# Scatters of blocks 3 to 7 spread over the next batch's first pass, and the row count of a block made one woven step later

## The chip, the cores and the metric

One NeuronCore of a Trainium2 chip runs the whole program. The metric is the device time of one execution in microseconds (us). TensorE is called PE, its weight load PEld, VectorE DVE, ScalarE ACT, GpSimd POOL, and SyncE, which here only issues DMAs, SP.

## The reference, cut to what matters

Two batches of 4096 rows of 256 numbers go through a gated attention unit, and then all 8192 rows go through a mixture of 32 experts, of which each row takes four. Each expert takes at most 1280 rows, in the order of the rows, and that is why the routing counts rows:

```python
qk, v = silu(x @ Wqk.T + bqk), silu(x @ Wv.T + bv)      # first pass: heads, scores, and a sum over all rows
lin_kv = einsum('bgnd,bgne->bde', lin_k, v) / n          # needs every row of the batch
out = gate * (quad_out + lin_out) @ Wo.T + bo            # second pass
x = x + layernorm(ln(out))                               # then a layer norm and the routing:
logits = xf @ wg.T                                       # 32 experts, the best 4 of the best 4 groups
pos = (cumsum(one_hot(idx)) * one_hot(idx)).sum(-1) - 1  # place of a row in its expert's queue
dest = where(pos < 1280, idx * 1280 + pos, none)         # slot of a row; buf[dest] = row
y = zeros.at[buf_tok].add(experts(buf))                  # and a shared expert for every row
```

## The kernel before, in words

**Blocks and passes.** The rows are cut into 16 blocks of 512, eight to a batch; a block is named by g, 0 to 15, and by m = g mod 8 within its batch. A batch has a first pass (`step_a`: norm, heads, scores, values, and the running sum `add_kv`, which needs all its blocks) and a second pass (`step_b`: gate, mix, output product, norms). Behind the second pass a block has four more stages: its norms, the routing logits, the choice of experts, and its slots. They lag by up to four steps (`LAG`). The last four blocks of batch 0 therefore finish in the first four steps of batch 1's first pass. These are the **woven steps** 8 to 11 (`step_both`): step g does the first pass of block g and the routing of block g - 4. Steps 12 to 15 are plain `step_a`. All engines meet (`meet`) at the end of each pass.

**Order.** Each engine has its own program, a queue written out by hand; semaphores tie them together. There is no scheduler: what stands behind a waiting instruction on its engine waits too.

**The pieces of a woven step g.** On PE in this order: `turn_x(g+1)` (eight transposes, L1501), `turn_xf(g-4)` (eight transposes, L1651, which wait for norm 3 of that block on ACT), `add_kv(g-1)` (L1520), `turn_heads(g)` (L1531), `logits(g-4)` (L1661, which wait for the slots of the block before), `queries(g+1)` (L1509, L1511), `values(g)` (L1539, L1541), `score_products(g)` (L1548), and last `count(g-4)` (L1685 to L1688), eleven small matmuls that count how many rows chose each expert. `count` waits for `hit`, the chosen experts, which DVE makes (L1215). On DVE: the statistics of three blocks, `q_and_k` (begins at L1087), the routing of block g-4 as far as its logits go, a wait for ACT's square roots, which stand behind the values on ACT, then `rotate(g+1)`, `experts` (ends in `hit`), `scores`, `weights`, and last `slots(g-4)` (L1246 to L1260), which reads what `count` wrote and makes the slots `dsti`. On POOL: `normalise(g+2)` (L509), `heads(g+1)` (L519, L524), `weigh_rows` (L551), and a scatter.

**The scatters.** `scatter(b, half)` is eight indirect DMAs of 128 rows each (L498), which carry the rows of block b to their slots in `xe_d`; POOL issues them. Before the change both halves of block 3 stand in the last step of batch 0's second pass, the halves of block 4 in steps 9 and 10, of block 5 in steps 11 and 12, of block 6 in steps 13 and 14, and of block 7 in the first two steps of batch 1's second pass. Step 15 has none.

**Step 12** is the first plain step behind the weave; the end of the pass is `add_kv(15)`, two copies on ACT, one instruction on DVE (`last_a`), and SP's load of the first block of the second pass, which waits for the last store of the values (L328, `store_v`).

Of the kernel before, what the change touches and what calls it, by code (L numbers as in the profile page):

```python
# [8 lines left out]
def build_program(nc, x, wqk_t, wv_t, wg_t, wo_t, ln1_w, ln1_b, bqk, bg, bv, bo, ln2_w, ln2_b,  # L9
# [13 lines left out]
    TB = BLK // P  # L23
# [33 lines left out]
    with ctx:  # L57
# [431 lines left out]
        def _(pool):  # L489
# [42 lines left out]
            def step_a(g, m):  # L532
                if m < NB - 2:
                    normalise(g + 2)
                if m < NB - 1:
                    heads(g + 1)
                if g == NB + 4:
                    scatter(5, 1)
                if g == NB + 5:
                    scatter(6, 0)  # L540
                if g == NB + 6:
                    scatter(6, 1)

            def last_a(b):
                pass
# [11 lines left out]
            def step_b(g, m, on):  # L557
                if on[1]:
                    weigh_rows(g - 1)
                if g == NB - 2:  # L560
                    normalise(NB)
                if g == NB - 1:
                    heads(NB)
                    normalise(NB + 1)
                if on[4]:
                    scatter(g - 4, 0)
                if g == NB + 0:
                    scatter(7, 0)
                if g == NB + 1:
                    scatter(7, 1)  # L570
                if on[4]:
                    scatter(g - 4, 1)

            def step_both(g, m, on):
                step_a(g, m)
                if on[1]:
                    weigh_rows(g - 1)
                if m == 1:
                    scatter(4, 0)
                if m == 2:  # L580
                    scatter(4, 1)
                if m == 3:
                    scatter(5, 0)

            def step_tail(g, m, on, sh):
                if on[1]:
# [390 lines left out]
        def _(dve):  # L977
# [138 lines left out]
                rotate(0)  # L1116

            def step_a(g, m):
                q_and_k(g)
                q_low(g)  # L1120
                if m < NB - 3:
                    x_stats(g + 3)
                if m < NB - 1:
                    rotate(g + 1)
                scores(g)
                if m < NB - 3:
                    x_scale(g + 3)
# [227 lines left out]
            def step_both(g, m, on):  # L1355
                routing = Own(dve, o_rt, (g - 4) * 10)
                if on[2]:
                    add_bias(g - 2)
                    stats_2(g - 2)
                if on[3]:  # L1360
                    stats_3(g - 3)
                if on[1]:
                    stats_1(g - 1)
                q_and_k(g)
                q_low(g)
                less_max(g - 4, routing, 2, 0)
                groups(g - 4, routing)
                if on[3]:
                    scales(0, g)
                x_stats(g + 3)  # L1370
                rotate(g + 1)
                experts(routing)
                scores(g)
                weights(g - 4)
                if on[2]:
                    add_x(g - 2, on[3])
                x_scale(g + 3)
                slots(g - 4, 2, TB * E)

            def step_tail(g, m, on, sh):  # L1380
                routing = Own(dve, o_rt, (g - 4) * 10)
# [89 lines left out]
        def _(pe):  # L1471
# [84 lines left out]
            def step_a(g, m):  # L1556
                if m < NB - 1:
                    turn_x(g + 1, 5)
                if m > 0:
                    add_kv(g - 1)  # L1560
                turn_heads(g, m)
                if m < NB - 1:
                    queries(g + 1, 5)
# [155 lines left out]
            def step_both(g, m, on):  # L1719
# [5 lines left out]
                    pe.wait_ge(a_v, g * TB)  # L1725
                turn_xf(g - 4, 0)
                if m > 0:
                    add_kv(g - 1)
                turn_heads(g, m)
                pe.wait_ge(d_rec, g - 4)  # L1730
                logits(g - 4, 2, 0)
                queries(g + 1, 5)
                values(g, m)
                score_products(g)
                count(g - 4, 2, TB * E)

            def step_tail(g, m, on, sh):
                if m == NB:
# [125 lines left out]
```

## Time and profile before

| | us |
|---|---|
| three runs, median (lowest to highest) | 1865.61 (1865.35 to 1868.85) |
| the profiled execution, its own time | 1868.7 |
| its span in the trace | 1866.9 |
| PE busy | 1609.8 (86%) |
| DVE busy | 997.6 (53%) |
| ACT busy | 917.1 (49%) |
| POOL busy | 966.2 (52%) |

The page follows the chain of work that ended last: 76% of the span is PE, 9% DVE, 6% ACT, 3% DMA, 2% POOL. Time is counted from the span's start: the first pass of batch 0 runs to 199 us, its second pass to about 406, the woven steps to about 532, the plain steps to 602, the second pass of batch 1 from 605. The experts fill the rest. A row of the timeline has the start, the length, the engine, the line and operation with its tiles, and in brackets how long the engine sat idle before it and what released it. Rows of equal instructions are merged, and matmuls overlap a little, so that the time a piece takes is best read from its start to the start of the next.

### The profile page before, as it was taken

How to read it: one execution, taken by the hardware profiler on the slowest of the kernel's cores; microseconds unless marked ns; L12 is line 12 of the kernel's file. 1: busy time of each engine (PE TensorE's matmuls, PEld its weight loads, DVE VectorE, ACT ScalarE, POOL GpSimd, SP SyncE). 2: the span in 40 equal slices, each digit the busy share in tenths (PEclk: the TensorE clock that was granted, in tenths of full speed). 3: DMA queues.
4: the chain of work that ended last, by engine and by line, in shares of the span. 5: the costliest groups of instructions: out<-in, count | busy, mean ns of one | idle time of the engine just before them, and what ended most of it. 6: DMA issues, size and time to landing. Idle time of an engine off the chain costs nothing.

```text
span 1866.9 us, 30368 instructions
## 1 busy us (share of the span) xinstructions
PE 1609.8 (86%) x11005; PEld 1396.5 (75%) x11005; DVE 997.6 (53%) x3036; ACT 917.1 (49%) x1693; POOL 966.2 (52%) x730
## 2 busy tenths in 40 slices
PE   3799999957599999868984999999999999999930
PEld 2555577644354677668984999999999999999930
DVE  3544146866653148865651555555555555555547
ACT  1343146544432256645641555555555555555545
POOL 0442012775466224743344577677777777777630
PEclk7799999968799999988996999999999999999975
DMA  3232324533434334534434566776687756667556
GB/s 116 83 132 91 141 91 169 202 135 131 149 142 154 147 128 146 181 122 154 140 123 143 145 148 158 173 181 150 163 179 183 172 160 152 164 160 165 120 143 248
DMA packets 176373, 279.14 MB, mean 150 GB/s; under 512 B 38460, under 2 KB 123880, under 8 KB 170590
## 3 DMA queue, kind: packets, MB, share of 16 engines
q1 hardware_dynamic: 107664, 194.96, 31.4%
q0 software_dynamic: 63168, 73.94, 18.8%
q10 hardware_dynamic: 5392, 8.29, 1.6%
q8 instruction: 89, 1.46, 0.3%
q14 instruction: 60, 0.48, 0.1%
HBM read 144.47 MB, written 186.52 MB: 177 GB/s over the span
## 4 chain that ended last, share of the span: by engine, by line
PE 76%; DVE 9%; ACT 6%; DMA 3%; POOL 2%; issue 2%; SPq 0%; POOLq 0%; ACTq 0%; DVEq 0%
PE bank L1490 13%; PE bank L1492 13%; PE bank L1491 13%; PE bank L1541 6%; PE bank L1629 5%; PE bank L1674 5%; PE bank L1574 4%; PE bank L1520 3%; PE bank L1642 3%; ACT yt L971 2%; PE bank L1511 2%; PE bank L1661 1%; DVE x2r L1454 1%; DVE st L1036 1%; PE bank L1531 1%
## 5 line engine op out<-in xcount | busy, mean ns | idle before, releaser
L632 POOL DMA_INDIRECT y_d<-eo,sx x320 | 503.2, 1572 | 241.8 <-ACT eo L929 129.0
L1490 PE MATMUL bank<-eh,wh 128*128 128x256 f32 x1536 | 454.7, 296 | 0.6 <-DVE el L1142 0.6
L1492 PE MATMUL bank<-eh,wl 128*128 128x256 f32 x1536 | 439.1, 286 | 0.0
L1491 PE MATMUL bank<-el,wh 128*128 128x256 f32 x1536 | 438.8, 286 | 0.0
L498 POOL DMA_INDIRECT xe_d<-row,dsti x256 | 266.2, 1040 | 178.3 <-issue 72.4
L1490 PEld LDWEIGHTS bank<-eh,wh 128*128 128x128 f32 x1536 | 298.9, 195 | 1.0 <-DVE el L1142 1.0
L1491 PEld LDWEIGHTS bank<-el,wh 128*128 128x128 f32 x1536 | 299.2, 195 | 0.0
L1492 PEld LDWEIGHTS bank<-eh,wl 128*128 128x128 f32 x1536 | 298.4, 194 | 0.0
L1147 DVE TENSOR_TENSOR hf<-bank,sa 128x512 f32<-128x512 f32 x192 | 132.2, 689 | 187.3 <-ACT sa L736 187.3
L736 ACT ACTIVATE sa<-bank 128x512 f32<-128x512 f32 x192 | 114.6, 597 | 225.0 <-PE bank L1492 225.0
L1490 PE MATMUL bank<-wh,hh 128*128 128x256 f32 x768 | 217.6, 283 | 3.1 <-DVE hl L1152 3.1
L1492 PE MATMUL bank<-wh,hl 128*128 128x256 f32 x768 | 217.4, 283 | 0.0
L1491 PE MATMUL bank<-wl,hh 128*128 128x256 f32 x768 | 217.3, 283 | 0.0
L741 ACT ACTIVATE hh<-hf 128x512 fp32r<-128x512 f32 x192 | 121.3, 632 | 170.2 <-DVE hf L1147 170.2
L1152 DVE TENSOR_TENSOR hl<-hf,hh 128x512 fp32r<-128x512 f32 x192 | 133.1, 693 | 134.0 <-ACT hh L741 134.0
L1142 DVE TENSOR_TENSOR el<-bank,eh 128x512 fp32r<-128x512 f32 x192 | 132.3, 689 | 126.9 <-ACT eh L731 126.7
L551 POOL TENSOR_TENSOR yb<-yb,w2b 128x1024 f32<-128x1024 f32 x16 | 37.8, 2362 | 241.4 <-ACT yb L779 241.3
L1490 PEld LDWEIGHTS bank<-wh,hh 128*128 128x128 f32 x768 | 147.7, 192 | 3.5 <-DVE hl L1152 3.5
L1491 PEld LDWEIGHTS bank<-wl,hh 128*128 128x128 f32 x768 | 147.5, 192 | 0.0
L1492 PEld LDWEIGHTS bank<-wh,hl 128*128 128x128 f32 x768 | 147.4, 192 | 0.0
L731 ACT ACTIVATE eh<-bank 128x512 fp32r<-128x512 f32 x192 | 114.2, 595 | 39.0 <-PE bank L1574 39.0
L929 ACT ACTIVATE eo<-bank,sx 128x256 f32<-128x256 f32 x320 | 131.7, 462 | 1.8 <-PE bank L1492 1.8
(200 smaller groups left out, 2897.4 us busy)
## 6 DMA issues: line engine op xcount, KB each, us to landing
xg<-xe_d SPq DMA_DIRECT2D x160, 289.0 KB, 3.1
wld<-in_w SPq DMA_DIRECT2D x96, 256.0 KB, 4.7
vt_d<-vt SPq DMA_DIRECT2D x16, 1024.0 KB, 3.9
vt<-vt_d SPq DMA_DIRECT2D x16, 1024.0 KB, 7.2
xa<-in_x SPq DMA_DIRECT2D x16, 512.0 KB, 4.0
xt_d<-xt SPq DMA_DIRECT2D x16, 512.0 KB, 3.3
xt<-xt_d SPq DMA_DIRECT2D x16, 512.0 KB, 5.8
xb<-in_x SPq DMA_DIRECT2D x16, 512.0 KB, 5.5
```

The costliest lines, as they stand in the source:

```text
L498: pool.indirect_dma_start(xe_d, bass.IndirectOffsetOnAxis(ap=dsti[q][:, j:j + 1], axis=0), rowb[q][:, j // TOPK, :], None, bounds_check=NS ...
L632: pool.indirect_dma_start(y_d, bass.IndirectOffsetOnAxis(ap=sx[buf][:, t, 0:1], axis=0), eo[buf][:, t, :], None, bounds_check=NT - 1, oob_ ...
L731: nc.scalar.activation(eh[q][:, :, :], bank[bk][:, :].rearrange("p (k n) -> p k n", k=KD), ACT.Copy) \
L736: nc.scalar.activation(sa[q][:, :, :], bank[bk][:, :].rearrange("p (k n) -> p k n", k=KD), ACT.Silu) \
L741: nc.scalar.activation(hh[q][:, :, :], hf[q][:, :, :], ACT.Copy).then_inc(a_hh, 1)
L929: ins = nc.scalar.activation(eo[buf][:, t, :], bank[6 + c % 2][:, t * D:(t + 1) * D], ACT.Copy, scale=sx[buf][:, t, 1:2].bitcast(F32))
L1142: nc.vector.tensor_tensor(el[q][:, :, :], bank[bk][:, :].rearrange("p (k n) -> p k n", k=KD), eh[q][:, :, :].bitcast(F32), ALU.subtract).t ...
L1147: nc.vector.tensor_tensor(hf[q][:, :, :], bank[bk][:, :].rearrange("p (k n) -> p k n", k=KD), sa[q][:, :, :], ALU.mult).then_inc(d_hf, 1)
L1152: nc.vector.tensor_tensor(hl[q][:, :, :], hf[q][:, :, :], hh[q][:, :, :].bitcast(F32), ALU.subtract) \
L1490: nc.tensor.matmul(dst_, ah, bh, start=start, stop=False, **kw)
L1491: nc.tensor.matmul(dst_, ah, bl, start=False, stop=False, **kw)
L1492: return nc.tensor.matmul(dst_, al, bh, start=False, stop=stop, **kw)
```

## The change

The count of a block moves from the end of its woven step to the next step, behind `turn_x`, `turn_xf` (and, in step 12, behind `add_kv`), and DVE's `slots` moves with it, to just before `q_and_k` of the next step. In the woven steps `queries` now stands ahead of `logits`. The scatters of blocks 3 to 6 take one half in each of the steps 8 to 15, and both halves of block 7 stand in the first step of the second pass.

```diff
@@ POOL
             def step_a(g, m):
                 if m < NB - 2:
                     normalise(g + 2)
                 if m < NB - 1:
                     heads(g + 1)
-                if g == NB + 4:
-                    scatter(5, 1)
-                if g == NB + 5:
-                    scatter(6, 0)
-                if g == NB + 6:
-                    scatter(6, 1)
+                if g >= NB:
+                    scatter(3 + m // 2, m % 2)
...
             def step_b(g, m, on):
-                if on[4]:
+                if on[4] and g != NB - 1:
                     scatter(g - 4, 0)
-                if g == NB + 0:
-                    scatter(7, 0)
-                if g == NB + 1:
-                    scatter(7, 1)
-                if on[4]:
                     scatter(g - 4, 1)
+                if g == NB:
+                    scatter(NB - 1, 0)
+                    scatter(NB - 1, 1)
 
             def step_both(g, m, on):
-                step_a(g, m)
+                normalise(g + 2)
+                heads(g + 1)
                 if on[1]:
                     weigh_rows(g - 1)
-                if m == 1:
-                    scatter(4, 0)
-                if m == 2:
-                    scatter(4, 1)
-                if m == 3:
-                    scatter(5, 0)
+                scatter(3 + m // 2, m % 2)
@@ DVE
             def step_a(g, m):
+                if g == NB + LAG:
+                    slots(NB - 1, 2, TB * E)
                 q_and_k(g)
...
                     stats_1(g - 1)
+                if m > 0:
+                    slots(g - 5, 2, TB * E)
                 q_and_k(g)
...
                 x_scale(g + 3)
-                slots(g - 4, 2, TB * E)
@@ PE
                     add_kv(g - 1)
+                if g == NB + LAG:
+                    count(NB - 1, 2, TB * E)
                 turn_heads(g, m)
...
                 turn_xf(g - 4, 0)
                 if m > 0:
+                    count(g - 5, 2, TB * E)
                     add_kv(g - 1)
                 turn_heads(g, m)
+                queries(g + 1, 5)
                 pe.wait_ge(d_rec, g - 4)
                 logits(g - 4, 2, 0)
-                queries(g + 1, 5)
                 values(g, m)
                 score_products(g)
-                count(g - 4, 2, TB * E)
```

**PE, seam between steps 8 and 9.** The tiles are `hit` (chosen experts), `xn` and `row` (rows to be transposed), `vt` and `hr` (values and heads), `xft` (routing input). Before, from the last rows of `count` to the logits:

```order
L1687 MATMUL bank<-hit,ones_b 128x32 x3
L1688 MATMUL bank<-hit,tri 128x32
L1501 MATMUL bank<-cst,xn 128x128 x8
L1651 MATMUL bank<-cst,row 128x128 x8
L1520 MATMUL bank<-vt,hr 64x512 x4
L1531 MATMUL bank<-cst,hr 128x128 x8
L1661 MATMUL bank<-wr,xft 128x32 x8
```

After, first from the score products to the first rows of `count`, then from its last rows on:

```order
L1541 MATMUL bank<-qqt,kkt 128x128 x4
L1494 MATMUL bank<-cst,xn 128x128 x8
L1646 MATMUL bank<-cst,row 128x128 x8
L1680 MATMUL bank<-hit_was,ones_b 128x32
L1683 MATMUL bank<-hit,tri 128x32
```

```order
L1682 MATMUL bank<-hit,ones_b 128x32 x3
L1683 MATMUL bank<-hit,tri 128x32
L1513 MATMUL bank<-vt,hr 64x512 x4
L1524 MATMUL bank<-cst,hr 128x128 x8
L1502 MATMUL bank<-qb_f,ones_r 128x64
```

The count, which waits for `hit`, has come to stand behind the two sets of transposes and right ahead of `add_kv`, and behind `turn_heads` the queries (L1502) stand where the logits stood.

**DVE, seam between steps 8 and 9.** `slot`, `top_s` and `dsti` belong to the slots, `yb` and `st` to the statistics of other blocks, `qqt` begins `q_and_k(9)`. Before:

```order
L1048 SCALAR_TENSOR_TENSOR nm_a<-mv_a,rs_a 128x4
L1246 SCALAR_TENSOR_TENSOR slot<-bank,cst 128x128
L1249 TENSOR_TENSOR slot<-slot,bank 128x128
L1250 TENSOR_TENSOR hit_all<-hit_all,hsum 128x32
L1252 CAST hit_was<-hit_all 128x32
L1253 TENSOR_TENSOR slot<-slot,hit 128x128
L1255 MEMSET gate_cell 128x1
L1257 MAX top_s<-slot 128x8 x4
L1260 TENSOR_SCALAR dsti<-top_s 128x16
L1285 TENSOR_TENSOR yb<-yb,b2b 128x1024
```

After, where the statistics end:

```order
L1031 BN_AGGR mv_b<-st 128x2 x4
L1238 SCALAR_TENSOR_TENSOR slot<-bank,cst 128x128
L1241 TENSOR_TENSOR slot<-slot,bank 128x128
L1242 TENSOR_TENSOR hit_all<-hit_all,hsum 128x32
L1244 CAST hit_was<-hit_all 128x32
L1245 TENSOR_TENSOR slot<-slot,hit 128x128
L1247 MEMSET gate_cell 128x1
L1249 MAX top_s<-slot 128x8 x4
L1252 TENSOR_SCALAR dsti<-top_s 128x16
L1077 COPY qqt<-bank 64x512
```

The slots have moved past the statistics of the next step; everything from `hit` to `q_and_k` is the same set of instructions in another order.

**POOL, steps 13 to 15 and the start of the second pass** (with the numbers of the buffers: row_1 is block 5, row_2 block 6, row_3 block 7). Before:

```order
L498 DMA xe_d<-row_2,dsti2 40960x289 x8
L519 TENSOR_TENSOR hd<-u,gam 128x1024
L524 TENSOR_TENSOR hd<-hd,bet 128x1024
L498 DMA xe_d<-row_2,dsti2 40960x289 x8
L498 DMA xe_d<-row_3,dsti3 40960x289 x8
L551 TENSOR_TENSOR yb<-yb,w2b 128x1024
L498 DMA xe_d<-row_3,dsti3 40960x289 x8
```

After:

```order
L498 DMA xe_d<-row_1,dsti1 40960x289 x8
L519 TENSOR_TENSOR hd<-u,gam 128x1024
L524 TENSOR_TENSOR hd<-hd,bet 128x1024
L498 DMA xe_d<-row_2,dsti2 40960x289 x16
L498 DMA xe_d<-row_3,dsti3 40960x289 x16
L547 TENSOR_TENSOR yb<-yb,w2b 128x1024 x4
```

Eight more DMAs stand between the last `heads` and the meeting at the end of the pass (the second eight of row_2), and sixteen behind it.

## Rows read from the trace of the kernel before

**Rows 1.** Busy time by stretch: length, PE, PEld, DVE, ACT, POOL, clock, DMA, GB/s.
```profile
443.00:476.00 33.00, 22.22 (x127) 14.79 (x128) 25.88 (x101) 15.47 (x27) 17.65 (x15) 0.81 0.43 148
```

**Rows 2.** Waits between 80 and 700 us: waiter, releaser, total us, times, longest.
```profile
PE bank L1685 <- DVE hit L1215: 34.3, 5, 10.3
```

**Rows 3.** Timeline of step 8, ACT and PE: start, us, line, tiles, idle before.
```profile
412.11 1.06 ACT L677 ACTIVATE xt<-bank 128x512 f32<-128x512 f32 x2
...
414.25 2.44 PE L1661 MATMUL bank<-wr,xft 128*128 128x32 f32 x16 [2.66 <-issue]
416.51 0.67 PE L1509 MATMUL bank<-qb_f,ones_r 128*128 128x64 f32 x2
...
421.63 0.77 PE L1539 MATMUL bank<-vb_r,ones_r 128*128 128x512 f32 x1
```

**Rows 4.** Busy time by stretch within step 8, columns as in Rows 1.
```profile
416.00:418.00 2.00, 2.00 (x11) 2.00 (x11) 1.96 (x11) 0.07 (x1) 1.52 (x2) 0.50 0.37 141
```

**Rows 5.** Timeline around step 9, DVE and PE.
```profile
442.80 0.23 DVE L1215 TENSOR_SCALAR hit<-mr_e 128x128 bf16<-128x128 f32 x1
...
451.73 1.97 PE L1661 MATMUL bank<-wr,xft 128*128 128x32 f32 x16 [0.37 <-DVE dsti L1260]
...
453.53 0.41 PE L1509 MATMUL bank<-qb_f,ones_r 128*128 128x64 f32 x2
...
456.21 0.48 PE L1539 MATMUL bank<-vb_r,ones_r 128*128 128x512 f32 x1
...
456.27 0.65 DVE L1087 COPY qqt<-bank 64x512 f32<-64x512 f32 x1
```

**Rows 6.** Timeline around step 10, DVE and PE.
```profile
475.37 0.23 DVE L1215 TENSOR_SCALAR hit<-mr_e 128x128 bf16<-128x128 f32 x1
...
476.05 1.95 PE L1501 MATMUL bank<-cst,xn 128*128 128x128 f32 x8
...
479.63 4.00 PE L1520 MATMUL bank<-vt,hr 128*64 128x512 f32 x8
...
484.25 0.68 DVE L1087 COPY qqt<-bank 64x512 f32<-64x512 f32 x1
...
488.87 0.48 PE L1539 MATMUL bank<-vb_r,ones_r 128*128 128x512 f32 x1
```

**Rows 7.** Timeline of steps 11 to 13, DVE and PE.
```profile
508.01 0.23 DVE L1215 TENSOR_SCALAR hit<-mr_e 128x128 bf16<-128x128 f32 x1
...
520.62 0.48 PE L1539 MATMUL bank<-vb_r,ones_r 128*128 128x512 f32 x1
...
528.59 1.16 PE L1548 MATMUL bank<-qqt,kkt 64*128 64x128 f32 x8
...
538.01 1.10 PE L1531 MATMUL bank<-cst,hr 128*128 128x128 f32 x8
...
550.59 1.09 PE L1501 MATMUL bank<-cst,xn 128*128 128x128 f32 x8
551.62 3.65 PE L1520 MATMUL bank<-vt,hr 128*64 128x512 f32 x8
555.19 1.09 PE L1531 MATMUL bank<-cst,hr 128*128 128x128 f32 x8
```

**Rows 8.** Timeline of POOL and SP; DMA issues of two short stretches (KB, us to landing).
```profile
503.53 2.67 POOL L498 DMA_INDIRECT xe_d<-row,dsti  x1 [0.30 <-issue]
...
542.24 2.35 POOL L519 TENSOR_TENSOR hd<-u,gam 128x1024 f32<-128x1024 f32 x1 [2.43 <-ACT u L685]
...
605.00 0.97 POOL L498 DMA_INDIRECT xe_d<-row,dsti  x1 [12.89 <-DVEq L246]
...
602.15 0.32 SPq L345 DMA_DIRECT2D xt<-xt_d  x1
...
vt_d<-vt SPq DMA_DIRECT2D x1, 1024.0 KB, 6.1
...
vt_d<-vt SPq DMA_DIRECT2D x1, 1024.0 KB, 3.8
```

## The prediction

> **What bounds the kernel now.** I read first the page's chain of work: it is PE nearly throughout, so only a place where PE waits can give time back. Then I read the busy time by stretch and the waits. In a woven step PE does 22.2 us of work in 33 us, at a mean clock of 0.81 [rows 1]. The longest wait there is `count` for `hit`: 34.3 us in all, 10.3 at the longest [rows 2]. It comes about as a loop: the values of step g end on PE, ACT's roots stand behind them, DVE's statistics, `rotate` and `experts` behind the roots, `hit` behind these, and PE stands at the count. The timeline then says what PE does when `hit` has come. Before, that is count, two sets of transposes, `add_kv`, `turn_heads`, logits, queries, and then the values, which close the loop. So a woven step is worth what lies between `hit` and the values: 456.21 - 443.03 = 13.2 us in step 9 [rows 5], 488.87 - 475.60 = 13.3 in step 10 [rows 6], 520.62 - 508.24 = 12.4 in step 11 [rows 7] (`hit` is taken at its end). Work that moves out of this stretch into PE's wait is gained, if DVE does not become the later one.
>
> **The change part by part.** All instructions stay; only places change.
>
> Step 8: the queries need `xt`, which ACT has at 412.11 + 1.06 = 413.17; the logits, which stood first, began at 414.25 after a gap of 2.66 [rows 3]. PE goes on 1.1 us earlier, and the logits' input is there before the queries end. Bounds: -1.1, and -3.5 if the shorter gap also spares the half-speed clock that followed (0.50, [rows 4]), with which the queries took 5.12 from 416.51 to 421.63 against 2.68 from 453.53 to 456.21 [rows 3, 5]. I take **-1.1**, the part that needs no clock.
>
> Step 9: DVE now does the statistics of two blocks ahead of the slots. Between `hit` and `q_and_k` the instructions are the same, so the slots end where `q_and_k(9)` began: 456.27 - 443.03 = 13.24 us after `hit` [rows 5]. Behind them the logits wait (that wait stood there before too, but was over after 0.37), take 453.53 - 451.73 = 1.8, and the values begin at 15.0 instead of 13.2: **+1.9**, a loss. The count's wait now holds `add_kv`, the heads, queries and all behind them, but these had stood behind it before as well. PE has a second wait in this step: count 0.45 (475.60 to 476.05, [rows 6]), `add_kv` 3.57, `turn_heads` 1.1 [rows 7], queries 2.68 make 7.8, so PE stands idle for some 5 us before the logits, and the clock may fall again. Nothing in the trace shows the logits or values behind such a gap; the nearest row is the stretch behind the 10.3 us wait, where two sets of transposes took 479.63 - 476.05 = 3.58 against 2 x 1.03 and `add_kv` 4.00 against 3.57 [rows 6, 7]: 1.5 + 0.4 = 1.9 lost. From below: 0, if the clock holds. From above: logits and all four values groups at the ratio 5.12/2.68 = 1.9, which is 1.6 + 0.9 x 7.97 (528.59 - 520.62, [rows 7]) = 8.8. I take **+1.9**, the nearest row.
>
> Step 10: one statistic only. The slots end 484.25 - 475.60 = 8.65 after `hit` [rows 6]. PE needs 0.45 + 3.57 + 1.1 + 2.68 = 7.8 with a full clock, so at best DVE sets the logits and the values begin at 8.65 + 1.8 = 10.45, which is -2.8. The half-speed start, which lay on the transposes, now lies in part on `add_kv`; `turn_xf` runs inside the wait, a few us ahead. I take the 1.5 that the transposes lost: 9.3 + 1.8 = 11.1, **-2.2**. With `add_kv`, heads and queries all at half speed it would be 0.45 + 1.9 x 7.35 + 1.8 = 16.2, +2.9. Step 11 has no statistics ahead of the slots, so PE alone counts: 11.1 - 12.4 = **-1.3**; bounds 9.6 - 12.4 = -2.8 and +3.8.
>
> Seam of steps 11 and 12: from the score products to `turn_heads(12)` 538.01 - 528.59 = 9.4 [rows 7], with a wait of 1.9 and the half-speed start behind it. After, the transposes and `add_kv(11)` stand ahead of the count and cover the wait: 1.1 + 1.03 + 3.57 + 0.45 = 6.2, **-3.2**. The slots there wait some 1.5 us for the count, and `q_and_k(12)` behind them; its reader, the score products, comes only behind all four groups of values. No cost.
>
> Scatters: 64 DMAs in the woven and plain steps before, 64 now, the same one half in each of steps 9 to 14; block 3's sixteen leave the end of batch 0's second pass, where `normalise(10)` stood behind them. That frees nothing on PE, because `xn(10)` is not read until step 9's transposes; I cost it at 0. In step 9 `normalise(11)` now stands behind the first half and comes 5 us later, and so does SP's load behind it; its reader on DVE stands behind ACT's roots, and these behind the values. Step 15 gets a half that was not there. POOL sat idle for 12.89 us at the end of that pass [rows 8], and eight DMAs at 0.97 + 0.30 take 10.2: 2.7 to spare. POOL follows PE there rather than leading it (at 542.24 it had waited 2.43 for ACT), so a faster weave moves both.
>
> One of these DMAs took 2.67 under DVE's `rotate`, against 0.97 [rows 8]. The Trainium skill, "SBUF — State Buffer", section "Who interferes with whom", has this as a rule: DVE in its two-port modes keeps GpSimd from writing descriptors, and the other blocks for the whole instruction. The trace agrees for single DMAs; if all eight were held like that one, they would take 23.8 and the meeting would come 10.9 late, a sum of +7.8; but DVE's last `rotate` is over before step 15, so I stay with 10.2.
>
> What the half in step 15 does cost is traffic. The last store of the values landed in 3.8 us with no scatter beside it, while another with one took 6.1 [rows 8], and SP's load at 602.15 waited for the last one as much as for PE. Bounds 0 and +2.3; I take **+0.9**. The sixteen DMAs of block 7 fall in a stretch where POOL has nothing else but `weigh_rows`, a step later: 0.
>
> Sum: -1.1 + 1.9 + 1.9 - 2.2 - 1.3 - 3.2 + 0.9 = **-3.1 us**. With a clock that never fell, and no more gained in step 8, it would be -1.1 + 1.9 - 2.8 - 2.8 - 3.2 + 0.9 = -7.1; so the forecast holds 4.0 us of half-speed loss. The profiled execution's own time of 1868.7 would become 1865.6; it lies 3.1 over the median of the runs shown, 1865.61, which becomes **1862.5**.
>
> **The rivals.** *The clock holds through step 9's second wait.* Then that 1.9 goes, -5.0, 1860.6. For it: after the waits shown, full speed is back within some 4 us; against it: a gap of only 2.66 us in step 8 was followed by half speed [rows 3, 4].
>
> *The weave is slower, by the clock.* One long wait of PE becomes two in step 9, with `turn_xf` alone between, and in steps 10 and 11 `add_kv` follows the wait instead of the transposes. If half speed lasts through step 9's logits and values (+8.8 in place of 1.9) and through `add_kv` in the next two (0.45 + 6.8 + 1.1 + 2.68 + 1.8 = 12.8: -0.5 and +0.4), the sum is -1.1 + 1.9 + 8.8 - 0.5 + 0.4 - 3.2 + 0.9 = +7.2, 1872.8. It decides once the half-speed loss passes 7.1 + 3.7 = 10.8 us. For it: step 8, where queries and logits stayed slow; against: three restarts that were over within `add_kv`. The Trainium skill, "TensorE: Matmul & The Clock Gate", section "HAM oscillation — how this bites in real kernels", speaks for this rival: matmuls that follow each wait for data start at half rate, every time anew. The trace agrees with the half-rate start; how long it lasts differs by place.
>
> *The wait only moves.* DVE and a cold `add_kv` eat what the transposes gave: steps 10 and 11 at -0.5 and +0.4, and the rest as forecast, gives -1.1 + 3.8 - 0.5 + 0.4 - 3.2 + 0.9 = +0.3, 1865.9. That the change does not do what it says I leave out: the order of the instructions shows it.
>
> **How the numbers follow.** About 0.2% (3.7 us) is what a measurement of this kernel can tell from no change. The forecast (-3.1, within it) gets 0.44, the clock that holds (faster) 0.40, the wait that only moves (same) 0.08, the slower weave 0.08. So faster 0.40, same 0.52, slower 0.08. The range goes from the better case with nearly all of step 8's bound, -7.0, to the wait that only moves with 0.8 more of the store's bound, +1.1: 1858.6 to 1866.7; it leaves out the slower weave and the far tail of the better case.
>
> **What would show it.** After: count waits for `hit` in PE's steps 9 to 11 should lie behind `turn_xf` and be shorter than 10.3; step 9 should show a new wait of the logits for `dsti` of 3 to 5 us; from `hit` to the values about 15 to 17 us in step 9, 10.5 to 11.5 in step 10, 9.6 to 11.5 in step 11; from score products to `turn_heads(12)` about 6.2. POOL should be ready for the meeting before DVE is. The prediction is wrong if step 9 costs over 4 us, if step 10 gains nothing, or if the load at the end of the pass comes over 2 us after `add_kv`.

## The result, and the profile after

The changed kernel takes 1873.7 us (median) against 1866.8 us for the kernel before on the same chip. The ratio is 1.0036, with a 95% interval of 1.0022 to 1.0050: slower by 0.36%, some 6.7 us. One of the six executions of the changed kernel took 2183 us at a mean granted clock of 0.736, where the others had 0.928 to 0.940, and the ratio leaves it out. The forecast was 1862.5 us, and the range ended at 1866.7, so the time lies outside it and on the other side of no change.

The profiled execution of after took 1870.9 us with a span of 1869.1. On its page the chain of work differs in one place: GpSimd's sequencer (POOLq, the meeting of the engines between the passes), which had no share worth printing before, now has 2% of the span.

```profile
PE 71%; DVE 10%; ACT 7%; DMA 3%; issue 3%; POOL 3%; POOLq 2%; SPq 0%; ACTq 0%; DVEq 0%
```

The waits of the weave changed as the prediction said. The 34.3 us that PE spent at the count [rows 2] are down to 4.3, PE now waits first for the `row` of ACT (`turn_xf`, up to 6.4 in a step), and a wait of the logits for `dsti` has come up in one step. Waits of after: waiter, releaser, us in all, times, longest.

```profile
PE bank L1646 <- ACT row L769: 19.2, 3, 6.4
...
PE bank L1680 <- DVE hit L1207: 4.3, 4, 1.5
PE bank L1656 <- DVE dsti L1252: 3.3, 1, 3.3
```

**Step 9 of after**, timeline of DVE and PE. `hit` ends at 437.31; the logits wait for `dsti`, which stands behind `add_bias` and two sets of statistics; the values begin at 453.50, 16.2 us after `hit`, where it was 13.2 [rows 5].

```profile
437.08 0.23 DVE L1207 TENSOR_SCALAR hit<-mr_e 128x128 bf16<-128x128 f32 x1
443.51 1.22 DVE L1277 TENSOR_TENSOR yb<-yb,b2b 128x1024 f32<-128x1024 f32 x1
446.50 1.37 DVE L1026 BATCH_NORM_STATS2 st<-x2b 128x6 f32<-128x256 f32 x4
449.84 0.17 DVE L1252 TENSOR_SCALAR dsti<-top_s 128x16 int32<-128x16 f32 x1
...
450.07 3.62 PE L1656 MATMUL bank<-wr,xft 128*128 128x32 f32 x16 [3.27 <-DVE dsti L1252]
453.50 0.77 PE L1532 MATMUL bank<-vb_r,ones_r 128*128 128x512 f32 x1
...
463.79 1.16 PE L1541 MATMUL bank<-qqt,kkt 64*128 64x128 f32 x8
```

The granted clock there, by stretches of 4 us (length, PE busy, clock, DMA share, GB/s): the lower level (0.50) holds on behind the wait, through the logits and half of the values, so that the values group takes 463.79 - 453.50 = 10.3 us instead of 7.97 [rows 7].

```profile
446.00:450.00 4.00, 0.80 (x8) 0.75 0.91 275
450.00:454.00 4.00, 3.93 (x17) 0.50 0.64 232
454.00:458.00 4.00, 4.00 (x7) 0.50 0.39 131
458.00:462.00 4.00, 4.00 (x12) 0.97 0.11 37
```

**The end of the pass of after**, timeline of POOL, DVE and PE. POOL issues its last scatter of the pass until 595.94, DVE is done with `kvl` at 596.61, SP had issued the loads at 594.74. Then nothing runs until 606.1: DVE, POOL and PE all wait 9.5 to 11.5 us for POOL's part of the meeting (line 246, the wait on the other engines' reports). Before, POOL's idle time there was 12.89 and DVE ended it [rows 8].

```profile
594.97 0.97 POOL L498 DMA_INDIRECT xe_d<-row,dsti  x1 [0.30 <-issue]
606.95 0.97 POOL L498 DMA_INDIRECT xe_d<-row,dsti  x1 [11.01 <-issue]
...
595.93 0.68 DVE L1123 SCALAR_TENSOR_TENSOR kvl<-bank,kvd 64x512 fp32r<-64x512 f32 x1 [3.40 <-ACT kvd L711]
606.11 0.08 DVE L1155 MEMSET mv_b<- 128x24 f32 x1 [9.49 <-POOLq L246]
...
591.01 3.65 PE L1513 MATMUL bank<-vt,hr 128*64 128x512 f32 x8
606.19 3.75 PE L1624 MATMUL bank<-xt,wg 128*128 128x512 f32 x4 [11.53 <-POOLq L246]
```

It isn't the data that is late. In the busy times by stretch (PE, PEld, DVE, ACT, POOL, clock, DMA share, GB/s) the DMA engines move nothing in the last 4 us of the wait:

```profile
598.00:602.00 4.00, 0.00 (x0) 0.00 (x0) 0.00 (x0) 0.00 (x0) 0.00 (x0) 0.53 0.66 271
602.00:606.00 4.00, 0.00 (x0) 0.00 (x0) 0.00 (x0) 0.00 (x0) 0.00 (x0) 0.50 0.00 0
```

Where the time went, by the starts of PE's groups in each trace (us from one line to the next; the names are those of the code, the numbers of steps in brackets). A step 9, 10 or 11 runs from score products to score products; "mix" is the first matmul group of the second pass.

| stretch | before | after |
|---|---|---|
| turn_x(9) starts at | 406.24 | 401.52 |
| to score(8) | 25.38 | 24.38 |
| step 9 | 32.55 | 37.89 |
| step 10 | 32.67 | 30.28 |
| step 11 | 31.75 | 30.50 |
| score(11) to values(12) | 12.95 | 9.56 |
| values(12) to add_kv(15) | 56.89 | 56.88 |
| add_kv(15) to first mix | 7.15 | 15.18 |
| first to second mix | 5.09 | 5.90 |

The weave gains 2.7 us (192.19 to 189.49, the second to the seventh row) and the end of the pass loses 8.0 (the eighth row): +5.3 in all, where 6.7 was measured. The last row is not counted: it is 5.93 in a second profile of the kernel before, and 4.79 in scatter_only below, whose first mix comes just as late. Nor is the 2.7 exact, since two profiles of one kernel can differ by 5 us in the weave (below). The 4.7 us by which turn_x(9) comes earlier lie ahead of any instruction that the change moves; they are taken up below.

### The profile page after: what moved, and what is told of

Read it like the earlier page. It is cut to its first block, busy times and chain, and to the rows that moved or that the text cites. A ratio compares the mean times of both kernels' runs of the same rounds, so it can differ in the third digit from the quotient of the medians.

```text
span 1869.1 us, 30368 instructions
## 1 busy us (share of the span) xinstructions
PE 1613.3 (86%) x11005; PEld 1395.1 (75%) x11005; DVE 992.0 (53%) x3036; ACT 915.9 (49%) x1693; POOL 962.4 (51%) x730
## 4 chain that ended last, share of the span: by engine, by line
PE 71%; DVE 10%; ACT 7%; DMA 3%; issue 3%; POOL 3%; POOLq 2%; SPq 0%; ACTq 0%; DVEq 0%
PE bank L1483 13%; PE bank L1485 13%; PE bank L1484 13%; PE bank L1534 5%; PE bank L1624 5%; PE bank L1569 4%; PE bank L1669 3%; PE bank L1513 3%; PE bank L1637 2%; ACT yt L961 2%; DVE st L1026 1%; PE bank L1504 1%; POOLq L246 1%; POOL xe_d L498 1%; PE bank L1656 1%
## 5 line engine op out<-in xcount | busy, mean ns | idle before, releaser
L498 POOL DMA_INDIRECT xe_d<-row,dsti x256 | 261.5, 1022 | 177.2 <-issue 85.3
L1624 PE MATMUL bank<-xt,wg 128*128 128x512 f32 x256 | 125.9, 615 | 15.4 <-POOLq L246 11.5
```

Of the source, the lines that this page charges most:

```text
L498: pool.indirect_dma_start(xe_d, bass.IndirectOffsetOnAxis(ap=dsti[q][:, j:j + 1], axis=0), rowb[q][:, j // TOPK, :], None, bounds_check=NS ...
L1624: ins = nc.tensor.matmul(bank[c % 2][:, :], wg[:, k, c * P:(c + 1) * P], xt[g % 2][:, k, :], start=(k == 0), stop=(k == KD - 1))
```

## The experiments

Three theories stood at the start. **A:** the meeting's `drain` on POOL takes some 10 us after POOL's last scatter, and the change issues that one too near to the end. **C:** the weave lost the time. **B** is traffic alone, as the prediction had it. All ratios are to runs of the kernel before on the same chip, with 95% intervals; kernels that ran on different chips are compared by these ratios.

### The two halves of the change apart

scatter_only is the kernel before with GpSimd's part of the change alone (all its lines that call `scatter`, of which the core stands here), weave_only the kernel before with everything else of it:

```diff
 scatter_only, against before:
-                if g == NB + 6:
-                    scatter(6, 1)
+                if g >= NB:
+                    scatter(3 + m // 2, m % 2)
 weave_only, against before:
+                    count(g - 5, 2, TB * E)
                     add_kv(g - 1)
...
-                count(g - 4, 2, TB * E)
```

> The kernel before with GpSimd's new scatter plan alone; the matrix and vector orders stay as before. Theory A (the meeting's drain on GpSimd needs some 10 us after the last indirect DMA has been issued, and this plan issues the last one some 8 us nearer to the point where the other engines are ready): slower than before by 7 to 9 us, the first mix matmul after add_kv(15) starts some 15 us after add_kv(15) instead of 7.15, VectorE's and GpSimd's first work behind the meeting ends an idle stretch of 9 to 11 us released by GpSimd's queue. Rival B (the drain costs nothing; what matters is eight DMAs more in the last step, as the prediction had it): slower by 0.9 us or not at all. Rival C (the weave alone is what lost time): the same as before within 1 us.

> The kernel before with the new matrix and vector orders of the woven steps (count and slots one step later, queries ahead of logits); the scatters stay where they were, each block's as early as before; the last scatters of the pass are those of the old plan. Theory A (the weave gains, the end of the pass loses through GpSimd's late issue): faster than before by 2 to 3.5 us, with add_kv(15) to the first mix matmul still near 7 us. Rival C (the weave is what costs): slower than before by 3 to 7 us.

scatter_only: 1.0033 (1.0020 to 1.0046), add_kv(15) to the first mix 15.18, to the hundredth as in the changed kernel. The same waits stand there, POOL's from its last issue at 600.36 + 0.97 = 601.33:

```profile
612.34 0.97 POOL L498 DMA_INDIRECT xe_d<-row,dsti  x1 [11.01 <-issue]
...
611.50 0.08 DVE L1153 MEMSET mv_b<- 128x24 f32 x1 [9.49 <-POOLq L246]
```

weave_only: 0.9992 (0.9983 to 1.0002), with 7.11 at the end of the pass. So the scatters carry the loss, as A said, and C falls; but the weave's own gain is smaller than the 2 to 3.5 us expected and can't be told from none.

In weave_only step 9 took even longer, 40.75 us. Its logits waited 6.23 us for `dsti`, against 2.23 in half_after_meeting (the kernel of the next section, with the same weave and the scatters spread). `dsti` came 2.7 us later behind `hit`, and 2.15 of these lie in one DVE instruction of `slots`, which took 2.43 us instead of 0.28 while the second instruction of `heads` was under way on POOL; the rest of the longer wait is PE's, which came to it 1.3 us sooner. Timeline of DVE, POOL and PE of weave_only:

```profile
452.49 2.43 DVE L1255 TENSOR_TENSOR slot<-slot,hit 128x128 f32<-128x128 f32 x1
...
452.39 2.38 POOL L524 TENSOR_TENSOR hd<-hd,bet 128x1024 f32<-128x1024 f32 x1
...
455.70 3.62 PE L1666 MATMUL bank<-wr,xft 128*128 128x32 f32 x16 [6.23 <-DVE dsti L1262]
```

The two end together, at 454.92 and 454.77. The Trainium skill, "SBUF — State Buffer", section "Who interferes with whom", has it that a DVE instruction with two inputs in SBUF contends with a GpSimd instruction that reads there, and that the one that issued first goes first; the rows agree.

### The end of the pass: what the drain waits for

half_after_meeting takes the eight DMAs out of step 15 of the changed kernel:

```diff
-                if g >= NB:
+                if g >= NB and m < NB - 1:
                     scatter(3 + m // 2, m % 2)
...
                 if g == NB:
+                    scatter(NB - 2, 1)
                     scatter(NB - 1, 0)
```

> The changed kernel, but the last step of the first pass has no scatter: the second half of block 6 goes behind the meeting, beside block 7. Theory A: the loss at the end of the pass goes, add_kv(15) to the first mix matmul comes back to 6.5 to 8 us, and the kernel is 2 to 4 us faster than before (8 to 9 us faster than the changed one). Rival B (scatter traffic anywhere near the end slows the first mix): it stays within 2 us of the changed kernel, since eight more DMAs now lie in the first steps of the second pass. Rival C (the weave costs): slower than before by 3 us or more.

0.9972 (0.9962 to 0.9981): 5 us faster than before, a little more than the 2 to 4 expected, and 12 us faster than the changed kernel. From add_kv(15) to the first mix it takes 7.04 again, and DVE ends POOL's idle time:

```profile
601.86 0.97 POOL L498 DMA_INDIRECT xe_d<-row,dsti  x1 [12.30 <-DVEq L246]
...
601.22 0.08 DVE L1156 MEMSET mv_b<- 128x24 f32 x1 [0.34 <-issue]
```

Of the 12 us between these two kernels, which differ in the place of eight DMAs alone, their traces show 8.1 at the end of the pass (15.18 against 7.04). The rest is not seen there; the execution of half_after_meeting that was profiled was the slowest of its nine (1865.8 us against a median of 1861.5).

no_drain leaves the scatters where the change put them and alters POOL's report at this one meeting:

```diff
-            eng.drain().then_inc(ph[name], 1)
+            if name == "pool" and n == 3:
+                nc.gpsimd.memset(pool_cell[:, :], 0.0).then_inc(ph[name], 1)
+            else:
+                eng.drain().then_inc(ph[name], 1)
```

> The changed kernel with its scatters where it has them; at the meeting between the passes GpSimd reports by a one-element memset of a cell of its own, in place of the drain. Theory A in its narrow form (the drain instruction itself waits some 10 us after the last issue): the memset runs within 1 us of the last indirect DMA's issue, the meeting is released some 9 us earlier, and the kernel is 2 to 4 us faster than before. Rival A2 (it is GpSimd's own queue that is behind, and any instruction after the DMAs comes as late as the drain did): the memset runs 9 to 11 us after the last issue and the time stays at 6 to 7 us slower than before. Rival B (traffic): the time stays, with the meeting early but the mix slow.

0.9989 (0.9981 to 0.9998), 2 us faster than before. The memset ran at the end of the last scatter's issue, and the meeting was DVE's again. So POOL's queue was not behind: the wait is in the drain itself (the narrow form of A), and A2 and B fall. Timeline of POOL, DVE and PE of no_drain:

```profile
598.78 0.97 POOL L502 DMA_INDIRECT xe_d<-row,dsti  x1 [0.30 <-PEq L250]
599.74 0.13 POOL L248 MEMSET pool_cell<- 128x1 f32 x1
...
600.77 0.08 DVE L1159 MEMSET mv_b<- 128x24 f32 x1 [0.34 <-issue]
...
602.75 3.62 PE L1628 MATMUL bank<-xt,wg 128*128 128x512 f32 x4 [4.27 <-DMA xt<-xt_d]
```

Here the traffic can be seen too: the first mix waits for the load of `xt` and comes 7.92 after add_kv(15), 0.9 later than without scatters beside it.

one_late asks whether the drain's length is that of a backlog. One of the eight DMAs is issued alone, after score_products(15), the others behind the meeting:

```diff
                 if g >= NB and m < NB - 1:
                     scatter(3 + m // 2, m % 2)
+                if g == NBLK - 1:
+                    pool.wait_ge(p_s, NBLK)
+                    scatter(NB - 2, 1, 1)    # first of the eight
```

> As half_after_meeting, but one of the eight DMAs kept back is issued in the first pass, alone, after score_products(15); the other seven stay behind the meeting. The DMA before it has ended some 13 us earlier. Theory A1 (the drain lasts a fixed 10 us or so after the last issue, whatever was queued before): the last issue ends some 1.3 us after add_kv(15) starts, the meeting comes 11 to 11.5 us after it, add_kv(15) to the first mix matmul takes 11.5 to 12.5 us instead of 7.04, and the kernel is 4 to 6 us slower than half_after_meeting. Theory A3 (the drain works off a backlog of DMAs, about 0.6 us or more for each of the last sixteen): with one DMA queued it lasts 1 to 2 us, lies beside the sums behind add_kv(15), and the time is that of half_after_meeting within 1 us.

0.9992 (0.9983 to 1.0001), so 3.7 us slower than half_after_meeting, with 10.75 from add_kv(15) to the first mix. A single DMA after 6.57 us of rest holds the meeting for 604.65 - 595.85 = 8.8 us; in the changed kernel, with sixteen in one row, it was 606.11 - 595.94 = 10.2. The price is nearly fixed, not one for each DMA; theory A3 falls. The loss is a little under what A1 expected (11.5 to 12.5 for the stretch, 4 to 6 us in all).

```profile
594.88 0.97 POOL L498 DMA_INDIRECT xe_d<-row,dsti  x1 [6.57 <-PE bank L1545]
...
604.65 0.08 DVE L1159 MEMSET mv_b<- 128x24 f32 x1 [5.02 <-POOLq L246]
```

Nor does the drain end with the scatters' data. The last packets of the queue that carries them moved by 601.0 us in after, by 601.25 in scatter_only and by 597.75 in one_late (read in quarters of a us), and the first instruction behind the meeting came 5.1, 10.3 and 6.9 us later. Counted from the end of the last issue it is 10.2, 10.2 and 8.8. What the drain does in that time stays open.

### The weave: what step 9 lost

slots_first is half_after_meeting with `slots` ahead of `add_bias` and the statistics:

```diff
                 routing = Own(dve, o_rt, (g - 4) * 10)
+                if m > 0:
+                    slots(g - 5, 2, TB * E)
                 if on[2]:
                     add_bias(g - 2)
...
-                if m > 0:
-                    slots(g - 5, 2, TB * E)
                 q_and_k(g)
```

> As half_after_meeting, with slots(g-5) on VectorE ahead of add_bias and the statistics in steps 9 to 11. Theory (step 9 lost its 5 us because logits(5) had to wait for slots(4), which stood behind 4.7 us of add_bias and statistics, and because TensorE then ran the logits and values at the lower clock): logits(5) no longer waits for dsti, values(8) to values(9) falls from 36.98 us (14.93 to 9.40 to 27.58 in that trace) by 2 to 5 us, and the kernel is 2 to 5 us faster than half_after_meeting, that is 1857 to 1860 us. Rival (step 9 is set by the row that turn_xf waits for and by the clock that the count's old wait no longer holds up; the wait for dsti only fills a gap): logits(5) starts up to 2 us earlier, but values(9) and the total stay within 1 us.

0.9936 (0.9923 to 0.9949): 12 us faster than before and 6.7 faster than half_after_meeting, more than the 2 to 5 expected. Run once more as slots_first_2 it gave 0.9940 (0.9924 to 0.9955), 1857.2 against 1867.4, by the ratio within what was expected of it and by the time 1.2 over. From turn_x(9) to the first mix its two traces take 192.6 and 192.3 us, against 197.9 in half_after_meeting and 199.3 and 204.4 in two profiles of before; so this stretch accounts for 5.3 to 5.6 of the 6.7, and for 7 to 12 of the 12.

> slots_first once more, beside the next kernel on one chip: 1852.5 to 1856 us, 0.5 to 0.8% faster than before, if its first result holds; 1860 us or more if that was a lucky chip.

Step 9 takes 30.3 us (30.5 in slots_first_2) instead of 37.3. Timeline of DVE and PE of slots_first: `dsti` is ready 1 us before the logits come to need it, and they follow the queries without a gap.

```profile
447.60 0.30 DVE L1253 TENSOR_SCALAR dsti<-top_s 128x16 int32<-128x16 f32 x1
447.68 1.22 DVE L1278 TENSOR_TENSOR yb<-yb,b2b 128x1024 f32<-128x1024 f32 x1
...
448.87 1.92 PE L1657 MATMUL bank<-wr,xft 128*128 128x32 f32 x16
450.63 0.48 PE L1533 MATMUL bank<-vb_r,ones_r 128*128 128x512 f32 x1
```

In half_after_meeting they waited, and the logits (456.30 - 452.90 = 3.40 us against 1.76) and the first values behind them ran at 0.50 (the last row is a stretch of 4 us, columns as for step 9 of after):

```profile
452.90 3.59 PE L1657 MATMUL bank<-wr,xft 128*128 128x32 f32 x16 [2.23 <-DVE dsti L1253]
456.30 0.77 PE L1533 MATMUL bank<-vb_r,ones_r 128*128 128x512 f32 x1
...
453.00:457.00 4.00, 4.00 (x18) 0.50 0.62 221
```

In slots_first the lower clock has gone with the wait. By stretches of 4 us, columns as for step 9 of after:

```profile
445.00:449.00 4.00, 4.00 (x35) 1.00 0.70 208
449.00:453.00 4.00, 4.00 (x24) 1.00 0.99 316
453.00:457.00 4.00, 4.00 (x12) 1.00 0.47 169
```

Of the 7.0 us that step 9 is shorter than in half_after_meeting, the logits' earlier start behind `hit` is 3.6 (the wait of 2.23, and most of the rest an `add_kv` ahead of it that ran 1.2 us longer there), the faster logits are 1.6 and the faster values 1.7. In all fourteen profiles, the six that have a wait of 1.59 us or more for `dsti` in step 9 take 9.0 to 10.4 us for its values; of the eight without one, seven take 7.96 or 7.97, and one, before_again, 10.34.

slots_old_scatter is slots_first with the scatter plan of before.

> As slots_first, but GpSimd keeps the scatter plan of before. Theory S (the spreading helps the weave: in weave_only score(8) to values(9) took 30.34 us against 27.58 with the scatters spread, since normalise(11) fell into step 9 beside VectorE's statistics): 2 to 3.5 us slower than slots_first_2. Rival (that was chance of the clock, and the spreading of the scatters is worth nothing but what it costs at the end of the pass): within 1 us of slots_first_2.

0.9941 (0.9928 to 0.9954), the same as slots_first_2 beside it; its weave, turn_x(9) to add_kv(15), is 185.29 us against 185.36 and 185.14 in the two traces of slots_first. The spreading of the scatters, half of the change, is worth nothing to the weave once `slots` stands ahead of the statistics.

seam_only keeps the count and slots of blocks 4 to 6 at the end of their own step and moves only block 7's:

```diff
-                if m > 0:
-                    count(g - 5, 2, TB * E)
-                    add_kv(g - 1)
+                if m > 0:
+                    add_kv(g - 1)
...
                 score_products(g)
+                if m < 3:
+                    count(g - 4, 2, TB * E)
```

(and `slots` on VectorE in the same manner, behind `x_scale`)

> As half_after_meeting, but counts and slots of blocks 4 to 6 at the end of their own woven step, as before the change; only block 7's goes into step 12. Theory (the gain of the weave is the seam, where the count no longer stands ahead of step 12; in step 9 the later count costs what it gains in steps 10 and 11): steps 9, 10 and 11 take the times of before again (score(8) to values(9) 24.1 to 24.6, values(10) 24.7, values(11) 23.8), score(11) to values(12) keeps its 9.57 instead of 12.95, and the kernel is within 2.5 us of half_after_meeting, 2 to 4 us faster than before without its gain at the pass's end. Rival (the later count gains in every step): slower than half_after_meeting by 3 us or more.

0.9979 (0.9969 to 0.9990). Steps 9, 10 and 11 take 32.1, 33.1 and 32.0 again, the seam keeps its 9.56, and the time lies 1.3 us over half_after_meeting. As the change was built, the later count gained in steps 10 and 11 about what it lost in step 9, and the seam was all that stayed; 1.3 us is within the intervals of the two.

queries_only is the kernel before with queries ahead of logits; logits_first is slots_first with logits ahead of queries:

```diff
                 pe.wait_ge(d_rec, g - 4)
                 logits(g - 4, 2, 0)
                 queries(g + 1, 5)      # queries_only: ahead of the two lines
```

> The kernel before with one edit: in the woven steps queries ahead of logits. The prediction's term for step 8: logits(4) waited 2.66 us for what VectorE made, and queries now fill that; expects 1.1 to 1.6 us less in step 8, nothing in steps 9 to 11, the total 1 to 2 us faster than before. Rival (the queries run at the lower clock where they now stand, and what they fill is given back): no change within 0.5 us.

> As slots_first, with logits ahead of queries again, as before the change. Theory (queries ahead of logits are worth nothing of themselves, since in queries_only the weave was no shorter than before, 192.96 against 192.19 us; the gain of slots_first is that logits(5) to logits(7) find dsti done): within 1.5 us of slots_first. Rival (they give step 8 the 1.1 us of the prediction, and steps 9 to 11 as much, now that the vector order no longer holds them up): 2 to 5 us slower than slots_first.

queries_only: 0.9992 (0.9983 to 1.0000), which can't tell the 1 to 2 us expected from the rival's none; its trace is no shorter in step 8 (25.82 from turn_x(9) to score(8) against 25.38). The queries began earlier, but at the clock's lower level, and the logits behind them too, 3.57 long where they had taken 2.44 [rows 3]:

```profile
409.19 0.69 PE L1509 MATMUL bank<-qb_f,ones_r 128*128 128x64 f32 x2 [2.60 <-ACT xt L677]
...
414.36 3.57 PE L1661 MATMUL bank<-wr,xft 128*128 128x32 f32 x16
417.74 0.77 PE L1539 MATMUL bank<-vb_r,ones_r 128*128 128x512 f32 x1
```

logits_first: 0.9972 (0.9956 to 0.9988), 6 us or more slower than slots_first, so here the rival was right and the theory wrong. With logits first, they waited 1.59 for `dsti` in step 9, and the queries and the first values ran at 0.50 again; step 9 took 35.4. By these traces the swap is worth nothing with the vector order of before, and some 6 us where it closes the last gap (190.95 against 185.2 from turn_x(9) to add_kv(15)).

```profile
451.19 1.97 PE L1657 MATMUL bank<-wr,xft 128*128 128x32 f32 x16 [1.59 <-DVE dsti L1253]
...
456.00:460.00 4.00, 4.00 (x14) 0.50 0.55 195
```

### How much of a trace is chance

> The kernel before, unchanged, profiled once more: how much of a difference between two profiles is chance. The profile shown of before starts turn_x(9) at 406.24 us, those of seven other kernels, none of which differs ahead of step 8, at 401.5 to 404.7 us; its stretch from turn_x(9) to add_kv(15) is 192.19 us and the rest of its span behind the third mix 1250 us. If the early 2 to 4 us are chance: turn_x(9) between 401 and 405 us here, and the stretch from turn_x(9) to add_kv(15) within 1 us of 192.2. If they are not: turn_x(9) at 406 us again. The time is that of before within 0.1% either way.

The kernel before, profiled once more: turn_x(9) at 404.87, and 197.31 us from there to add_kv(15) instead of 192.19; the time is the same (1.0004, 0.9990 to 1.0018). The second expectation failed by 5 us: in this trace the values of step 9 ran at 0.50, in the first they did not. The clock fell there with no wait of PE ahead of it: PE had been busy since 441.73.

```profile
448.00:452.00 4.00, 4.00 (x22) 1.00 0.70 184
452.00:456.00 4.00, 4.00 (x32) 0.82 0.93 345
456.00:460.00 4.00, 4.00 (x10) 0.50 0.00 0
```

So one trace of the weave holds some 5 us of chance, 4.1 of it in step 9 (36.6 against 32.55). Of the two, the trace on which the prediction rests is the commoner kind: scatter_only, queries_only and seam_only, which keep the count at the end of step 9, take 32.1 us for it. Such chance may be why half_after_meeting gains 5 us by its times and 1.4 by its trace against that of before (6.5 against before_again, from turn_x(9) to the first mix); that was not shown apart. The stretches with full clock (the seam, the end of the pass up to the first mix, the plain steps) repeat to 0.3 us in all fourteen profiled executions, but for the kernels where an edit changed them.

## Why the prediction failed, step by step

**The step that failed** is the one on POOL at the end of the pass: "POOL sat idle for 12.89 us ... eight DMAs at 0.97 + 0.30 take 10.2: 2.7 to spare." The idle time was taken as free. It held the drain, which the rows don't draw as work and which stands behind the last scatter. The end of the pass in the kernel before, POOL, DVE and PE:

```profile
591.14 0.97 POOL L498 DMA_INDIRECT xe_d<-row,dsti  x1 [0.30 <-issue]
...
604.37 0.08 DVE L1163 MEMSET mv_b<- 128x24 f32 x1 [0.34 <-issue]
...
598.43 3.65 PE L1520 MATMUL bank<-vt,hr 128*64 128x512 f32 x8
605.58 0.67 PE L1629 MATMUL bank<-xt,wg 128*128 128x512 f32 x1 [3.51 <-DMA xt<-xt_d]
```

The last issue ended at 592.11, 6.3 us ahead of the start of add_kv(15), and DVE's release came 604.37 - 592.11 = 12.3 us behind it. In after the release came 10.2 us behind the last issue, with POOL setting it. If the drain takes as long in the kernel before, 2.1 us were to spare, not 12.89. After, the last issue ended 4.9 us behind the start of add_kv(15), 11.2 us later than before, and the meeting had to move out by 9.1; it came 15.10 us behind that start instead of 5.94, 9.2 later. The first mix lost only 8.0, because before it had waited another 1.2 us for the load of `xt`, and after it found it there.

The rival that speaks of a late meeting was even priced, "if all eight were held like that one ... the meeting would come 10.9 late, a sum of +7.8"; the number was near the truth, the reason was not: the DMAs of step 15 took 0.97 to 1.41 each. Nor does the row given for it show the rule on two-port modes that is cited with it: the DVE instructions beside that DMA (`rotate`, L1072 to L1078) are TENSOR_TENSOR, and nothing here shows them in such a mode. What the profiles do show is that long issues lie beside such instructions: of 135 scatter issues over 1.3 us between 385 and 620 us in the fourteen profiles, 120 have TENSOR_TENSOR beside them for more time than any other DVE instruction.

Two of the prediction's own signs of being wrong came up: POOL was not ready for the meeting before DVE, and step 9 cost over 4 us. The load at the end of the pass came 0.1 us after add_kv(15) ended, as before.

**Store traffic**, +0.9: the store held nothing up (SP's load came 3.73 after the start of add_kv(15), 3.72 before). The size was right in another place: no_drain shows 0.9 on the load of `xt`.

**Step 9**, +1.9 for DVE's order and +1.9 for the clock: the mechanism was right, the wait of 3.27 lay where it was said (3 to 5), `hit` to values took 16.2 (15 to 17 was said). The order cost 1.4 (the logits began 12.8 us after `hit`, 13.24 was said). The clock's term was too small: the logits took 3.43 us instead of 1.8 and the values lost 2.3, which is 4.0 for the 1.9, and the whole step lost 5.3 instead of 3.8. The row chosen, the transposes behind a wait, was a stretch with less work in it than logits and values are. Against the second profile of before, whose values ran at 0.50 too, the step loses 1.3. The prediction names the Trainium skill's rule on restarts at half rate ("TensorE: Matmul & The Clock Gate", section "HAM oscillation — how this bites in real kernels") for its slower rival, and not for this term. The trace of after agrees with it here: the logits behind the wait of 3.27 ran at 0.50.

**Step 8**, -1.1: there in half of the traces. Of the ten that have queries ahead of logits in step 8, five reach score(8) 24.3 to 24.4 us after turn_x(9), 1.0 less than before's 25.38, as after does, and five need 25.7 to 26.0, as queries_only does. The two executions of slots_first fall one on each side (25.85 and 24.38), so that it is chance from one execution to the next; in queries_only the 1.1 us went to the clock.

**Step 10, step 11 and the seam**, -2.2, -1.3 and -3.2: by the trace of after -2.4, -1.3 and -3.4. In the other kernels with the same weave steps 10 and 11 gained 1.0 to 2.4 and 0.6 to 1.3. The seam took 6.05 or 6.06 in each, where 6.2 was said.

**The forecast as a whole**: the weave came to -2.7 in this trace where -4.0 had been summed; the end of the pass at +8.0 instead of +0.9 decided. A late meeting had no chance of its own, and the 8% for slower went to a clock rival that did not decide.

**The faster kernel.** slots_first, with the second half of block 6 behind the meeting and `slots` ahead of the statistics, is 0.6% faster than before in both runs, some 18 us by the ratios faster than the change as it was made.

## What to carry to other kernels

Idle time of an engine in front of a meeting need not be spare: see first what its own report has to wait for, and count from its last issue to the moment when someone else would have ended the meeting. Where a consumer's wait is moved, put the producer ahead of everything on its engine that nobody waits for; here `slots` ahead of the statistics was worth 6.7 us, more than the 5 us of the change without its last eight scatters. And profile the kernel before twice, since a stretch in which the clock changes its level differed by 5 us between two executions of the same program.

## What the runs showed of the hardware

A drain on GpSimd behind indirect DMAs took 8.5 to 9.8 us from the end of the last issue (8.8 and 10.2 to the first instruction behind the meeting, less the 0.34 that DVE needs when it is itself the last). One DMA standing before it or sixteen made 1.3 us of difference, and the drain did not end with the data: the release came 5.1 to 10.3 us after the last packet of the scatters, and by then the DMA engines had moved nothing at all for 4 us or more in after, and for over 1 us in one_late. A memset in its place ran within 0.01 us of the end of that issue.
